# Two softmax attention layers: probabilities divided by their row sums on Pool before they are transposed

## The chip, the cores and the metric

The kernel is one program on one core of a Trainium2 chip. It computes a small hybrid network of eight layers on 1024 tokens. The metric is the device time of one execution in microseconds (us). Before the change three timed runs gave 1801.20, 1804.87 and 1806.67 us, median 1804.87. Engines are named as in the profile: PE (matrix products), DVE (vector), ACT (scalar functions), Pool (GpSimd) and SP (issues DMAs). PSUM is the memory that PE writes to, in eight banks of 512 columns; the program calls it `banks`.

## The reference

Eight layers add to a residual stream x of shape (4, 256, 256): 4 sequences of 256 tokens with 256 channels. Each reads a layer norm of x. The change touches the third layer (here "layer one" or kind `b`) and the fifth ("layer two", kind `c`), both softmax attention with 16 heads of 16 channels:

```python
# third layer: one key and value head for all, strict causal mask
scores = einsum('bhtd,bsd->bhts', q, k) / 4
attn = softmax(where(s < t, scores, -1e30))
attn = attn * any(mask, -1)            # token 0 sees nothing: its row is zero
out = einsum('bhts,bsd->bhtd', attn, v) @ Wo.T + bo
# fifth layer: keys and values from a latent of 64 channels, one per head, window mask
mask = (ki <= qi) & ((qi - ki < 128) | (ki < 16))
out = einsum('bhqk,bkhd->bqhd', softmax(where(mask, scores, min)), v) @ Wo
```

The other layers are linear attention, a ternary feed-forward layer (twice), a mixture of experts (twice) and a gated delta rule; nothing in them is changed.

## The kernel before

Each layer is a stage: a block in which every engine has its own instruction list, written out by hand, with a barrier of all engines at either end. Inside a stage the engines wait for each other by counting semaphores; the order on an engine is the order in which the code emits it. No scheduler moves anything.

`softmax_attention` (L611 on) runs once for each of the two layers. It first projects queries, keys and values (`jobs`, PE with ACT copying to `soft_q_t` and `soft_k_t`, DVE copying values to `soft_v_pad`, which Pool has cleared). Then it goes through 24 units. A group g is one sequence and one half of the heads (8 heads), and has three units: query tile 0 (128 queries, 128 keys) with all 8 heads, query tile 1 (128 queries, 256 keys) with heads 0, 2, 4, 6, and query tile 1 with heads 1, 3, 5, 7. Each unit has 1024 score columns, two PSUM banks. Its steps are:

- Pool spreads the keys of a group so that one product serves several heads (`soft_k_blocks`, L660): every 6 units in layer one, every 3 in layer two.
- PE writes the mask into two banks (L711, bf16) and adds the scores (L716); the banks of units alternate, so scores of unit u wait until the exponentials of u-2 are through.
- DVE takes the maximum of each row and head (`row_max`, L796) and from it the shift -max/4 (L798).
- ACT computes the exponentials into `soft_probs` (L850, one instruction for each head).
- PE transposes them with eight products (`turn`, L728, banks 4 and 5). DVE copies bank 4 to `soft_probs_t` (L805), ACT copies bank 5 (L858).
- PE multiplies the transposed probabilities with the values (L750, bank 6) and with a matrix of ones (L759, bank 7), which gives the row sums in the layout of the output.
- After three units DVE inverts the sums (L811), in layer one clears the column of token 0 (L813), and scales the output into `soft_out_t` (L814).

PE and DVE hold three units at once: PE emits scores of u, `turn` of u-2, values of u-3; DVE the maximum of u, the copy of u-2 and, each third time, the scaling; ACT the exponentials of u and the copy of u-2.

Of the kernel before, what the change touches and what calls it, by code (L numbers as in the profile page):

```python
# [15 lines left out]
ALU = mybir.AluOpType  # L16
# [24 lines left out]
def constant_table():  # L41
# [10 lines left out]
        "pair_ones": np.tile(np.arange(64)[None, :] // 16 % 3 == 0, (P, 1)),  # L52
# [3 lines left out]
        "row_all": np.ones((P, 2)),  # L56
# [556 lines left out]
def softmax_attention(nc, c, kind):  # L613
# [5 lines left out]
    KEY_HALVES = 2 if latent else 1  # L619
    units = []  # L620
# [3 lines left out]
    with ExitStack() as ctx:  # L624
# [6 lines left out]
        probs, probs_t = sb("probs", [P, 2, 1024]), sb("probs_t", [P, 2, 8, P])  # L631
        top, shift = sb("top", [P, 4, 8]), sb("shift", [P, 4, 8])
        recip = sb("recip", [P, 2, SEQ_LEN])
# [3 lines left out]
        pair_ones = c.const("pair_ones").rearrange("p (e n) -> p e n", e=2)  # L637

        with stage(nc, "own_dve", "proj_ready", "act_copied", "v_copied", "latent_ready", "latent_copied", "pads_cleared",
                   "masks_ready", "k_spread", "scores_ready", "shift_ready", "probs_ready", "probs_turned",  # L640
                   "turned_first", "turned_second", "values_ready", "values_scaled") as (
                block, own_dve, proj_ready, act_copied, v_copied, latent_ready, latent_copied, pads_cleared,
                masks_ready, k_spread, scores_ready, shift_ready, probs_ready, probs_turned,
                turned_first, turned_second, values_ready, values_scaled):
# [8 lines left out]
            def _(pool):  # L653
                pool.memset(v_pad[:, :, :, :, :], 0.0).then_inc(pads_cleared, 1)
                for g in range(KEY_HALVES * SEQS):
                    s, half = divmod(g, KEY_HALVES)
                    pool.wait_ge(act_copied, jobs.index((1, half, s // 2)) + 1)
                    if g >= 2:
                        pool.wait_ge(scores_ready, (6 // KEY_HALVES) * (g - 1))
                    pool.tensor_tensor(k_blocks[:, g % 2, :, :],  # L660
                                       k_t[:, half, s * 256:(s + 1) * 256].unsqueeze(1).to_broadcast([P, 4, SEQ_LEN]),
                                       spread(c.const("head4"), [P, 4, SEQ_LEN]), ALU.mult).then_inc(k_spread, 1)

            @block.tensor
            def _(pe):
# [54 lines left out]
                def turn(u):  # L720
                    pe.wait_ge(probs_ready, u + 1)
                    if u:
                        pe.wait_ge(turned_first, u)
                        pe.wait_ge(turned_second, u)
                    else:
                        pe.wait_ge(v_copied, SEQS)
                    for i in range(8):
                        ins = pe.transpose(ps[:, 4 + i // 4, (i % 4) * P:(i % 4 + 1) * P],  # L728
                                           probs[:, u % 2, i * P:(i + 1) * P], c.const("ident"))
                    ins.then_inc(probs_turned, 1)  # L730

                def values(u):
                    s, half, tt, heads = units[u]
                    g = u // 3
                    pe.wait_ge(turned_first, u + 1)
                    pe.wait_ge(turned_second, u + 1)
                    if u == 0:
                        pe.wait_ge(pads_cleared, 1)
                    if g and u % 3 == 0:
                        pe.wait_ge(values_scaled, g)  # L740
                    nk = tt + 1
                    for odd in range(2):
                        for kb in range(nk):
                            for pair in range(4):
                                head = 2 * pair + odd
                                if head not in heads:
                                    continue
                                strip = slice(32 * pair, 32 * pair + 32)
                                moving = probs_t[:, u % 2, heads.index(head) * nk + kb, :]
                                pe.matmul(ps[strip, 6, tt * P:(tt + 1) * P],  # L750
                                          v_pad[:, 2 * s + kb, 4 * half + pair, 2 * odd:2 * odd + 2, :], moving,
                                          start=(odd == 0 and kb == 0), stop=(odd == 1 and kb == nk - 1))
                            for pair in range(4):
                                head = 2 * pair + odd
                                if head not in heads:
                                    continue
                                strip = slice(32 * pair, 32 * pair + 32)
                                moving = probs_t[:, u % 2, heads.index(head) * nk + kb, :]
                                ins = pe.matmul(ps[strip, 7, tt * P:(tt + 1) * P], pair_ones[:, odd, :], moving,  # L759
                                                start=(odd == 0 and kb == 0), stop=(odd == 1 and kb == nk - 1))  # L760
                    ins.then_inc(values_ready, 1)

                for u in range(len(units) + 3):
                    if u < len(units):
                        scores(u)
                    if 2 <= u <= len(units) + 1:
                        turn(u - 2)
                    if u >= 3:
                        values(u - 3)

            @block.vector
            def _(dve):
                own = OwnResults(dve, own_dve)
# [16 lines left out]
                def row_max(u):  # L790
# [3 lines left out]
                    if u >= 4:  # L794
                        dve.wait_ge(probs_ready, u - 3)
# [1410 lines left out]
```

## Time and profile before

| | |
|---|---|
| median of the runs | 1804.87 us |
| profiled execution | 1793.43 us |
| its span, first to last instruction | 1791.6 us |
| mean granted clock of PE | 0.924 |
| PE busy | 1475.0 us, 82% of the span |
| DVE busy | 1171.8 us, 65% |
| ACT busy | 857.8 us, 48% |
| Pool busy | 238.7 us, 13% |
| layer one, first mask product to end of the last scaling | 115.27 to 219.45 us |
| layer two, the same | 281.21 to 387.23 us |

Busy shares are averages over stages of very different kind, and the two layers are 12% of the span; the rows further down are from these two stages, unless their heading says otherwise. A row of the time line has the start, the duration, the engine, the line, the operation with its output and inputs, how often it is repeated, and in brackets how long the engine stood idle ahead of it and which result ended that. A product of f32 operands is two instructions of PE, so counts of PE are twice those in the code, but for transposes.

### The profile page before, as it was taken

What the parts mean: (1) busy time and instruction counts of PE and PEld (TensorE: products, weight loads), DVE (VectorE), ACT (ScalarE), POOL (GpSimd) and SP (SyncE); (2) the same over time, 40 slices, a digit from 0 to 9 for tenths busy, and PEclk for the clock granted to TensorE, in tenths of its full rate; (3) what the DMA queues carried; (4) which work ended last, traced back from release to release, by engine and by line L of the source; (5) the groups of instructions that cost most, each with busy time, mean ns of one, the idle gap of its engine ahead of it and who ended that gap; (6) DMA issues with size and microseconds to landing.
All of it is one profiled execution on the core that took longest, in us unless ns stands there. A gap on an engine that the chain in (4) does not pass through costs nothing. (4 is left out here: it accounts for less than half of the span.)

```text
span 1791.6 us, 36593 instructions
## 1 busy us (share of the span) xinstructions
PE 1475.0 (82%) x14408; PEld 1088.6 (61%) x14408; DVE 1171.8 (65%) x2837; ACT 857.8 (48%) x2287; POOL 238.7 (13%) x164
## 2 busy tenths in 40 slices
PE   6688868875672699999999999999999999964674
PEld 6444544554562257767776777777677677763463
DVE  4557554764115668878877888887888788835412
ACT  1135414532140355756665576567566656732222
POOL 1110021102450011011101101110110111010533
PEclk9799979996895799999999999999999999987887
DMA  9100000004272121122022112212220221112246
GB/s 315 47 1 1 2 0 1 1 1 133 61 143 73 39 60 19 55 61 66 14 59 61 39 35 61 66 18 56 60 54 19 61 66 18 44 20 59 85 130 133
DMA packets 172310, 100.13 MB, mean 56 GB/s; under 512 B 112505, under 2 KB 164262, under 8 KB 169835
## 3 DMA queue, kind: packets, MB, share of 16 engines
q1 hardware_dynamic: 164459, 89.34, 18.1%
q0 software_dynamic: 7680, 8.44, 2.7%
q8 instruction: 115, 1.88, 0.4%
q14 instruction: 56, 0.46, 0.1%
HBM read 72.89 MB, written 29.07 MB: 57 GB/s over the span
## 5 line engine op out<-in xcount | busy, mean ns | idle before, releaser
L1925 DVE SCALAR_TENSOR_TENSOR gd_fm<-banks,gd_taps,gd_fm 128x1020 f32<-128x1020 f32 (+2 forms) x192 | 244.1, 1273 | 34.1 <-ACT gd_fm L1730 29.5
L1459 PE MATMUL banks<-normed_t,weights 128*128 128x512 f32 x512 | 240.4, 609 | 14.4 <-PEq L112 8.1
L1911 POOL TENSOR_TENSOR gd_att_t<-gd_gram_q,gd_decay 128x1024 f32<-128x1024 f32 x32 | 75.1, 2366 | 916.6 <-DVE gd_sol L2044 916.6
L1459 PEld LDWEIGHTS banks<-normed_t,weights 128*128 128x128 f32 x512 | 95.2, 194 | 109.8 <-issue 96.9
L332 PE MATMUL banks<-weights,normed_t 128*128 128x256 f32 (+2 forms) x704 | 152.6, 376 | 5.3 <-PEq L112 5.3
L332 PEld LDWEIGHTS banks<-weights,normed_t 128*128 128x128 f32 x704 | 131.9, 203 | 21.4 <-issue 6.7
L1735 ACT ACTIVATE gd_fm<-gd_fm 128x1024 f32<-128x1024 f32 x64 | 68.1, 1064 | 136.4 <-DVE gd_fm L1925 136.4
L850 ACT ACTIVATE soft_probs<-banks,soft_shift 128x128 f32<-128x128 f32 (+1 forms) x256 | 84.7, 430 | 98.5 <-DVE soft_shift L798 80.2
L1530 PE MATMUL banks<-gd_w_out_head,gd_spare 128*128 128x256 f32 x512 | 113.3, 379 | 2.6 <-ACT gd_spare L1834 2.6
L1730 ACT ACTIVATE gd_fm<-banks,gd_taps 128x1024 f32<-128x1024 f32 x64 | 71.0, 1109 | 91.0 <-PE banks L1459 90.6
L1530 PEld LDWEIGHTS banks<-gd_w_out_head,gd_spare 128*128 128x128 f32 x512 | 97.2, 190 | 22.1 <-issue 9.9
L1124 DVE SCALAR_TENSOR_TENSOR moe_tanh<-moe_tanh,banks 128x176 f32<-128x176 f32 (+1 forms) x48 | 19.1, 398 | 130.0 <-ACT moe_tanh L1096 130.0
L796 DVE TENSOR_REDUCE soft_top<-banks 128x4 f32<-128x1024 f32 (+1 forms) x48 | 58.6, 1222 | 53.8 <-PE banks L716 53.8
L223 PE MATMUL banks<-consts,normed 128*128 128x128 f32 x128 | 28.7, 418 | 76.4 <-DVE normed L214 76.4
L995 POOL DMA_INDIRECT queue_rows<-moe_sent,moe_to_row x64 | 62.5, 976 | 187.2 <-issue 96.3
L1619 PE MATMUL banks<-gd_z_behind,gd_cross 128*128 128x128 f32 x512 | 66.6, 279 | 19.5 <-ACT gd_z_behind L1774 19.5
L1619 PEld LDWEIGHTS banks<-gd_z_behind,gd_cross 128*128 128x128 f32 x512 | 62.1, 192 | 29.7 <-ACT gd_z_behind L1774 26.1
L1813 ACT ACTIVATE gd_spare<-gd_core 128x128 f32<-128x128 f32 x256 | 75.2, 297 | 7.2 <-DVE gd_core L2000 7.2
L728 PEld LDWEIGHTS banks<-consts,soft_probs 128*128 128x128 f32 x384 | 41.8, 142 | 60.4 <-ACT soft_probs L850 50.9
L223 PEld LDWEIGHTS banks<-consts,normed 128*128 128x128 f32 x128 | 25.7, 222 | 79.8 <-DVE normed L214 68.1
L1497 PE MATMUL banks<-gd_fm 128*128 128x512 f32 x128 | 70.1, 632 | 3.6 <-DVE gd_a_t L1977 3.6
L1965 DVE TENSOR_TENSOR_SCAN gd_decay<-gd_decay,rows 128x1024 f32<-128x1024 f32 x32 | 72.9, 2280 | 0.0
(274 smaller groups left out, 3294.2 us busy)
## 6 DMA issues: line engine op xcount, KB each, us to landing
gd_decay<-decay_rows SPq DMA_DIRECT2D x16, 1024.0 KB, 5.0
moe_w_gu<-in_expert_gu SPq DMA_DIRECT2D x32, 352.0 KB
weights<-in_qkvz SPq DMA_DIRECT2D x16, 512.0 KB, 3.7
moe_w_down<-in_expert_down SPq DMA_DIRECT2D x32, 176.0 KB
token_sums<-consts SPq DMA_DIRECT2D x4, 1152.0 KB, 11.5
queue_rows<-consts SPq DMA_DIRECT2D x2, 2064.0 KB, 12.0
moe_queue<-queue_rows SPq DMA_DIRECT2D x32, 129.0 KB, 2.8
moe_summed<-token_sums SPq DMA_DIRECT2D x16, 256.0 KB, 4.5
```

The lines of the kernel that those rows point to most:

```text
L332: ins = pe.matmul(out, act_t[:, k, tile * P:(tile + 1) * P], w[:, k, :], start=(k == 0), stop=(k == halves - 1))
L850: ins = act.activation(probs[:, u % 2, h * w:(h + 1) * w], flat[:, h * w:(h + 1) * w], ACT.Exp, scale=0.25, bias=shift[:, u % 4, h:h + 1])
L1459: ins = pe.matmul(ps[:, 4 + 2 * (b % 2) + n, :], w_qkv[:, kk, b * P:(b + 1) * P], c.normed_t[:, kk, n * 512:(n + 1) * 512], start=(kk == 0 ...
L1497: ins = pe.matmul(ps[:, bank, :], fm[:, K, 2 * s * P:(2 * s + 1) * P], fm[:, 0:2, s * SEQ_LEN:(s + 1) * SEQ_LEN], start=True, stop=True)
L1530: ins = pe.matmul(ps[:, t // 2, (t % 2) * DM:(t % 2 + 1) * DM], spare[:, v, t * P:(t + 1) * P], wo[:, v, :], start=(v == 0), stop=(v == 1))
L1619: ins = pe.matmul(four(bank)[:, s, :], left_of(s), right_of(s), start=True, stop=True)
L1730: act.activation(fm[:, b, :].rearrange("p (s n) -> p s n", n=SEQ_LEN), by_seq(4 + 2 * (b % 2)), ACT.Copy, scale=taps[:, h, b, TAPS - 1:TAP ...
L1735: act.activation(fm[:, b, :], fm[:, b, :], ACT.Silu).then_inc(silued, 1)
L1813: act.activation(spare[:, v, t * P:(t + 1) * P], core[:, v, t, :], ACT.Square, accum_out=sumsq[:, v, t:t + 1]).then_inc(core_squared, 1)
L1911: pool.tensor_tensor(att[:, v, :, :], gram_q[:, :, :], decay[:, v, :, :], ALU.mult).then_inc(att_ready, 1)
L1925: ins = dve.scalar_tensor_tensor(out=to[:, :, back:], in0=by_seq(4 + 2 * (b % 2))[:, :, 0:SEQ_LEN - back], scalar=taps[:, h, b, TAPS - 1 - ...
L1965: dve.tensor_tensor_scan(steps, steps, starts[:, :], 0.0, ALU.mult, ALU.add).then_inc(decay_ready, 1)
```

## The change

- ACT's exponentials also add up each row (`accum_out`, into `soft_total`). The products with ones, their constant and bank 7's sums go.
- DVE inverts the sums of a unit, 8 or 4 columns (`invert_totals`). In layer one it multiplies the result with a column that is 0 for token 0 and 1 else (`row_valid`). The inversion over 256 columns, the clearing and the scaling of a group go; the output is copied (`copy_values`).
- Pool multiplies the probabilities of the unit in place with the inverses (`normalise_probs`), ahead of the transposes. Its spreadings of keys now stand between these products.
- `soft_probs` and the small columns are four deep instead of two (`DEPTH`).
- DVE copies both banks of transposed probabilities in one instruction; ACT copies none. `soft_probs_t` holds a whole group, for each head the blocks (query tile 0, keys 0), (query tile 1, keys 0), (query tile 1, keys 1).
- PE multiplies values once for a group: for keys 0 both query tiles in one product of 256 columns. Banks 6 and 7 alternate between groups.
- `turn` now follows the scores by three units instead of two, and the values of a group come four units behind its last unit's place in the loop.

```diff
             def _(pool):
...
+                def normalise_probs(u):
+                    nh = len(units[u][3])
+                    mine = probs[:, u % DEPTH, :].rearrange("p (h n) -> p h n", h=nh)
+                    pool.wait_ge(recip_ready, u + 1)
+                    pool.tensor_tensor(mine, mine, spread(recip[:, u % DEPTH, 0:nh], [P, nh, 1024 // nh]),
+                                       ALU.mult).then_inc(normalised, 1)
+
+                per_spread = 6 // KEY_HALVES
+                spread_keys(0)
+                spread_keys(1)
+                for u in range(len(units)):
+                    normalise_probs(u)
+                    if u % per_spread == per_spread - 2 and u // per_spread + 2 < KEY_HALVES * SEQS:
+                        spread_keys(u // per_spread + 2)
...
                 def turn(u):
-                    pe.wait_ge(probs_ready, u + 1)
+                    pe.wait_ge(normalised, u + 1)
                     if u:
-                        pe.wait_ge(turned_first, u)
-                        pe.wait_ge(turned_second, u)
+                        pe.wait_ge(turned_copied, u)
...
+                def values(g):
+                    s, half = divmod(g, 2)
+                    pe.wait_ge(turned_copied, 3 * g + 3)
...
+                    for i, (odd, kb) in enumerate(((0, 0), (0, 1), (1, 1), (1, 0))):
+                        seen = slice(0, 2) if kb == 0 else slice(2, 3)
+                        for pair in range(4):
+                            ins = pe.matmul(ps[32 * pair:32 * pair + 32, 6 + g % 2, kb * P:SEQ_LEN],
+                                            v_pad[:, 2 * s + kb, 4 * half + pair, 2 * odd:2 * odd + 2, :],
+                                            probs_t[:, g % 2, 2 * pair + odd, seen, :], start=(i == 0), stop=(i == 3))
                     ins.then_inc(values_ready, 1)
 
-                for u in range(len(units) + 3):
+                for u in range(len(units) + 5):
                     if u < len(units):
                         scores(u)
-                    if 2 <= u <= len(units) + 1:
-                        turn(u - 2)
-                    if u >= 3:
-                        values(u - 3)
+                    if 3 <= u <= len(units) + 2:
+                        turn(u - 3)
+                    if u >= 4 and (u - 4) % 3 == 2:
+                        values((u - 4) // 3)
...
+                def invert_totals(u):
...
+                    dve.wait_ge(probs_ready, u + 1)
+                    if u >= DEPTH:
+                        dve.wait_ge(normalised, u - DEPTH + 1)
+                    if latent:
+                        dve.reciprocal(r, total[:, u % DEPTH, 0:nh]).then_inc(recip_ready, 1)
+                    else:
+                        dve.reciprocal(r, total[:, u % DEPTH, 0:nh]).then_inc(inverted, 1)
+                        dve.wait_ge(inverted, u + 1)
+                        dve.tensor_scalar(r, r, c.const("row_valid")[:, tt:tt + 1], None, ALU.mult).then_inc(recip_ready, 1)
...
-                    dve.tensor_copy(probs_t[:, u % 2, 0:4, :].rearrange("p h n -> p (h n)"), ps[:, 4, :]).then_inc(turned_first, 1)
+                    dve.tensor_copy(to, from_banks).then_inc(turned_copied, 1)
...
-                for u in range(len(units) + 3):
+                for u in range(len(units) + 5):
                     if u < len(units):
                         row_max(u)
-                    if 2 <= u <= len(units) + 1:
-                        copy_turned(u - 2)
-                    if u >= 3 and (u - 3) % 3 == 2:
-                        scale_values((u - 3) // 3)
+                    if 1 <= u <= len(units):
+                        invert_totals(u - 1)
+                    if 3 <= u <= len(units) + 2:
+                        copy_turned(u - 3)
+                    if u >= 4 and (u - 4) % 3 == 2:
+                        copy_values((u - 4) // 3)
...
+                        ins = act.activation(probs[:, u % DEPTH, h * w:(h + 1) * w], flat[:, h * w:(h + 1) * w],
+                                             ACT.Exp, scale=0.25, bias=shift[:, u % DEPTH, h:h + 1],
+                                             accum_out=total[:, u % DEPTH, h:h + 1])
                     ins.then_inc(probs_ready, 1)
...
-                    act.activation(probs_t[:, u % 2, 4:8, :].rearrange("p h n -> p (h n)"), ps[:, 5, :],
-                                   ACT.Copy).then_inc(turned_second, 1)
```

Three places show what moves. The first is PE in the middle of layer one, from the scores of a group's first unit on, before: mask (`soft_mask`), scores (`soft_k_blocks`), transposes (`consts`, the identity), values and, again with `consts`, the sums.

```order
L711 MATMUL banks<-soft_mask_0_3,soft_eye_3 128x512 [waits probs_ready,k_spread]
L711 MATMUL banks<-soft_mask_0_3,soft_eye_3 128x512
L716 MATMUL banks<-soft_k_blocks,soft_q_t 128x512 x2
L728 MATMUL banks<-consts,soft_probs 128x128 [waits turned_second,turned_first,probs_ready]
L728 MATMUL banks<-consts,soft_probs 128x128 x7
L750 MATMUL banks<-soft_probs_t,soft_v_pad 32x128 [waits values_scaled,turned_second,turned_first]
L750 MATMUL banks<-soft_probs_t,soft_v_pad 32x128 x3
L759 MATMUL banks<-soft_probs_t,consts 32x128 x4
L750 MATMUL banks<-soft_probs_t,soft_v_pad 32x128 x4
L759 MATMUL banks<-soft_probs_t,consts 32x128 x4
```

And now, at a group's first unit, with the one set of values for the group before last:

```order
L724 MATMUL banks<-soft_mask_0_3,soft_eye_3 128x512 [waits probs_ready,k_spread]
L724 MATMUL banks<-soft_mask_0_3,soft_eye_3 128x512
L729 MATMUL banks<-soft_k_blocks,soft_q_t 128x512 x2
L740 MATMUL banks<-consts,soft_probs 128x128 [waits turned_copied,normalised]
L740 MATMUL banks<-consts,soft_probs 128x128 x7
L754 MATMUL banks<-soft_probs_t,soft_v_pad 32x256 [waits values_copied,turned_copied]
L754 MATMUL banks<-soft_probs_t,soft_v_pad 32x256 x3
L754 MATMUL banks<-soft_probs_t,soft_v_pad 32x128 x8
L754 MATMUL banks<-soft_probs_t,soft_v_pad 32x256 x4
```

The 16 products of values and sums that stood in every unit are gone from two units of three, and the third has 16 without sums, half of them twice as wide. The transposes wait for Pool (`normalised`) instead of ACT.

The second place is DVE in the same layer, before, at the end of a group: maximum (`soft_top`), shift, copy of the transposed probabilities, inversion, clearing, scaling.

```order
L796 TENSOR_REDUCE soft_top<-banks 128x4 [waits probs_ready,scores_ready]
L798 TENSOR_SCALAR soft_shift<-soft_top 128x4 [waits own_dve]
L805 COPY soft_probs_t<-banks 128x512 [waits values_ready,probs_turned]
L811 RECIPROCAL soft_recip<-banks 128x256 [waits values_ready]
L813 MEMSET soft_recip 128x1 [waits own_dve]
L814 TENSOR_TENSOR soft_out_t<-banks,soft_recip 128x256 [waits own_dve]
```

And now:

```order
L791 TENSOR_REDUCE soft_top<-banks 128x8 [waits probs_ready,scores_ready]
L794 TENSOR_SCALAR soft_shift<-soft_top 128x8 [waits top_ready]
L807 RECIPROCAL soft_recip<-soft_total 128x4 [waits normalised,probs_ready]
L809 TENSOR_SCALAR soft_recip<-soft_recip,consts 128x4 [waits inverted]
L821 COPY soft_probs_t<-banks 128x8x128 [waits probs_turned]
L826 COPY soft_out_t<-banks 128x256 [waits values_ready]
```

The inversion has moved from the end of a group into each unit, between the shift and the copy, and waits for the exponentials; the copy is twice as long.

The third place is Pool in layer two, before, from the clearing of the padded values on:

```order
L654 MEMSET soft_v_pad 128x4096
L660 TENSOR_TENSOR soft_k_blocks<-soft_k_t,consts 128x1024 [waits act_copied] x2
L660 TENSOR_TENSOR soft_k_blocks<-soft_k_t,consts 128x1024 [waits scores_ready,act_copied] x6
```

And a piece from the middle of the same layer now:

```order
L658 TENSOR_TENSOR soft_k_blocks<-soft_k_t,consts 128x1024 [waits scores_ready,act_copied]
L666 TENSOR_TENSOR soft_probs<-soft_probs,soft_recip 128x1024 [waits recip_ready] x3
L658 TENSOR_TENSOR soft_k_blocks<-soft_k_t,consts 128x1024 [waits scores_ready,act_copied]
```

Where Pool had 8 products of 1024 columns in the layer it has 32, and a spreading of keys stands behind the normalisation of a group's second unit.

## Rows read from the trace of the kernel before

**Rows 1.** Stretches: length; busy PE, PEld, DVE, ACT, POOL (count); PEclk, DMA, GB/s.

```profile
330.00:384.00 54.00, 46.34 (x630) 28.08 (x634) 35.97 (x48) 28.61 (x79) 3.78 (x2) 1.00 0.01 2
288.00:290.00 2.00, 2.00 (x9) 1.10 (x6) 0.99 (x1) 0.01 (x1) 0.88 (x1) 0.50 0.00 0
```

**Rows 2.** Waits, 115 to 220 us: total us, times, longest.

```profile
PEld banks L728 <- ACT soft_probs L850: 24.9, 17, 2.0
PE banks L728 <- ACT soft_probs_t L858: 11.7, 11, 1.7
```

**Rows 3.** Time line of PE, one unit late in layer one.

```profile
204.68 1.06 PE L728 MATMUL banks<-consts,soft_probs 128*128 128x128 f32 x8 [1.23 <-ACT soft_probs_t L858]
205.67 0.43 PE L750 MATMUL banks<-soft_probs_t,soft_v_pad 128*32 128x128 f32 x8
205.91 0.40 PE L759 MATMUL banks<-soft_probs_t,consts 128*32 128x128 f32 x8
206.13 0.40 PE L750 MATMUL banks<-soft_probs_t,soft_v_pad 128*32 128x128 f32 x8
206.35 0.40 PE L759 MATMUL banks<-soft_probs_t,consts 128*32 128x128 f32 x8
206.68 0.61 PE L711 MATMUL banks<-soft_mask,soft_eye 128*128 128x512 bf16 x2
208.28 1.09 PE L728 MATMUL banks<-consts,soft_probs 128*128 128x128 f32 x8
```

**Rows 4.** Time line, PE and DVE: where the legs of both layers begin and end.

```profile
115.27 0.59 PE L711 MATMUL banks<-soft_mask,soft_eye 128*128 128x512 bf16 x2
122.26 1.10 PE L728 MATMUL banks<-consts,soft_probs 128*128 128x128 f32 x8
219.03 0.42 DVE L814 TENSOR_TENSOR soft_out_t<-banks,soft_recip 128x256 f32<-128x256 f32 x1
281.21 0.61 PE L711 MATMUL banks<-soft_mask,soft_eye 128*128 128x512 bf16 x2
288.90 1.97 PE L728 MATMUL banks<-consts,soft_probs 128*128 128x128 f32 x8
376.19 1.09 PE L728 MATMUL banks<-consts,soft_probs 128*128 128x128 f32 x8
386.81 0.42 DVE L814 TENSOR_TENSOR soft_out_t<-banks,soft_recip 128x256 f32<-128x256 f32 x1
```

**Rows 5.** Groups of DVE instructions: busy us, mean ns; idle before (whole span).

```profile
L805 DVE COPY soft_probs_t<-banks 128x512 f32<-128x512 f32 x48 | 33.0, 688 | 13.5 <-PE banks L728 13.5
L945 DVE RECIPROCAL moe_stat<-moe_stat 128x8 f32<-128x8 f32 x2 | 0.4, 203 | 0.1
```

**Rows 6.** Time line of ACT: exponentials in layer one; squares with sums at 681.

```profile
127.21 2.17 ACT L850 ACTIVATE soft_probs<-banks,soft_shift 128x128 f32<-128x128 f32 x8 [1.31 <-PE banks L728]
131.22 1.57 ACT L850 ACTIVATE soft_probs<-banks,soft_shift 128x256 f32<-128x256 f32 x4 [1.36 <-DVE soft_shift L798]
681.46 0.30 ACT L1813 ACTIVATE gd_spare<-gd_core 128x128 f32<-128x128 f32 x1
681.65 0.19 ACT L1813 ACTIVATION_READ_ACCUMULATOR gd_spare<-gd_core 128x1 f32 x1
681.75 0.30 ACT L1813 ACTIVATE gd_spare<-gd_core 128x128 f32<-128x128 f32 x1
```

**Rows 7.** Time line of DVE and Pool around a spreading of keys, layer one.

```profile
133.73 1.22 DVE L796 TENSOR_REDUCE soft_top<-banks 128x4 f32<-128x1024 f32 x1 [1.93 <-PE banks L716]
133.84 1.89 POOL L660 TENSOR_TENSOR soft_k_blocks<-soft_k_t,consts 128x1024 f32<-128x1024 f32 x1 [28.60 <-PE banks L716]
134.99 0.78 DVE L798 TENSOR_SCALAR soft_shift<-soft_top 128x4 f32<-128x4 f32 x1
139.77 0.17 DVE L798 TENSOR_SCALAR soft_shift<-soft_top 128x8 f32<-128x8 f32 x1
```

**Rows 8.** Groups of Pool's products: busy us, mean ns; idle before (whole span).

```profile
L660 POOL TENSOR_TENSOR soft_k_blocks<-soft_k_t,consts 128x1024 f32<-128x1024 f32 x12 | 22.8, 1899 | 126.5 <-PE banks L716 121.9 <-ACT soft_k_t L836 4.7
L1911 POOL TENSOR_TENSOR gd_att_t<-gd_gram_q,gd_decay 128x1024 f32<-128x1024 f32 x32 | 75.1, 2366 | 916.6 <-DVE gd_sol L2044 916.6
```

## The prediction made before the run

> **What bounds the kernel now.** I read the page first: the span is 1791.6 us, and no engine is busy all through it (PE 82%, DVE 65%). The change touches only the two softmax layers, so I read those stages by themselves. The busy times of a stretch show PE at 46.3 of 54 us at a granted clock of 1.00 (its upper level, 2.4 GHz) while Pool works for 3.8 us [rows 1]. So PE sets the pace, with holes. The waits of the first layer name the holes: the transposes of a unit wait 24.9 us for ACT's exponentials and 11.7 us for ACT's half of the copy of the unit before [rows 2]. ACT runs both jobs in one queue, and this is the ring that is closed before: exponentials, copy, transposes, exponentials. Last I read the time line of PE in one unit [rows 3]: transposes 0.99 us (204.68 to 205.67), values and sums 1.01 (to 206.68), scores with their mask 1.60 (to 208.28), together 3.60. Over the layer a unit takes more: from the first transposes at 122.26 to those of unit 21 at 208.28 there are 21 units in 86.0 us, 4.10 each; the second layer takes 87.3 (288.90 to 376.19) [rows 3, 4].
>
> I cut each layer in three legs [rows 3, 4]: from the first mask product to the first transposes (7.0 and 7.7 us), the 21 units (86.0 and 87.3), and the rest to the end of the last scaling (219.45 and 387.23, so 11.2 and 11.0). Sums: 104.2 and 106.0, together 210.2 us. Nothing overlaps a layer from outside, since a barrier stands at either end; what a layer gains, the kernel gains.
>
> **The change part by part.**
> *PE.* The four groups of eight instructions of a unit start 0.24 us apart or less [rows 3]; two of four were for the sums. Twelve groups in three units become four, two of them with twice the columns: two by 0.215 (the four groups take 0.86 of the 1.01) and two by 0.43, with 0.15 to start, 1.45 us for three units instead of 3.03. PE's sum for three units falls from 3 x 3.60 = 10.8 to 3 x 2.60 + 1.45 = 9.25. If the wide groups cost no more than narrow ones it is 1.0 instead of 1.45, if nothing overlaps in them 1.9; I keep 1.45, since columns set the time of the other products.
> *ACT* loses its copies (48 of them) and adds up the sums. A product with such a sum stands in the trace: activation at 681.46, read of the sum at 681.65, next activation at 681.75 [rows 6]. An operation that waits for nothing starts some 0.1 before the end of the one ahead, so the read costs 0.09 of its 0.19. Eight exponentials take 2.17 us, four 1.57 [rows 6], so 2.92 and 1.95 now. ACT has 6.8 us of work in three units and bounds nothing by itself.
> *DVE* takes one maximum (1.22 us), one shift (0.17), one inversion (0.20 for eight sums; 0.18 for four is an estimate from it), in the first layer one product with the row mask (0.17, as the shift), and one copy of 1024 columns. That copy isn't in the trace: 512 columns take 0.69, the maximum over the same two banks 1.22 [rows 5, 7]; I take 1.22 (bounds 1.2 and twice 0.69). With 0.03 for a wait for itself and overlaps of 0.09 that is 2.75 us in a unit of the first layer and 2.55 in one of the second. The inversion over 256 columns and the scaling of a group go, a copy of 0.42 stays (the length of the old scaling in [rows 4]).
> *Pool* normalises: 48 products of 1024 columns. The spreading of keys has the same shape, with one operand repeated along the row: 1.90 us; two full operands elsewhere: 2.37 [rows 8]. I take 1.90.
>
> **What Pool's work does to DVE.** [Rows 7] show it: Pool runs from 133.84 to 135.73, the shift that DVE starts at 134.99 ends at 135.77 and takes 0.78 instead of 0.17. The maximum at 133.73, which reads the banks, takes its 1.22 beside the same Pool product. So the shift (and by its form the row mask) waits until Pool is done, a reader of PSUM does not, and I take that the copy does not. The Trainium skill says so too (SBUF — State Buffer, Who interferes with whom): copies and products with scalars within SBUF can take a port pair that Pool shares, and the later one waits for the whole instruction. By that rule the change pays 7 us for it, without it nothing; the trace agrees with its 0.78.
>
> In a unit the normalisation starts right after the inversion; before DVE's next shift lie a copy and a maximum, some 2.4 us against 1.9 + 0.1. So Pool alone doesn't stall the shift. But where a spreading of keys follows in Pool's queue, Pool is busy for 3.8 us and the next shift waits some 1.5: in layer two once in three units, in layer one twice in all.
>
> **The sum.** A hand-over between engines I take as 0.1 us, an estimate (two engines released by the same products start 0.11 apart in [rows 7]).
> Layer one, three units: in two of them DVE is the ring, 2.75 + 0.1 to 0.2 = 2.9; in the third PE with values, 1.00 + 1.45 + 1.60 = 4.05. Together 9.85.
> Layer two, ring of three units: spreading ends, shift 0.17, hand-over 0.1, eight exponentials 2.92, 0.1, scores 1.58, 0.1, maximum and shift and inversion 1.51, 0.1, normalisation 1.89, next spreading 1.89: 10.36 us.
> The new order lags one unit more, so the middle leg has 20 units, 6.67 threes: 6.67 x 9.85 + 2 x 0.7 (half of each stall lies under PE's values) = 67.1, and 6.67 x 10.36 = 69.1.
> First leg: scores 1.58, 0.1, maximum and shift 1.42, 0.1, exponentials 2.92, 0.1; scores 2 run beside exponentials of unit 1 (1.95), 0.1, scores 3 1.58: 9.8 in each layer. Last leg: transposes 1.02, copy 1.22 and two hand-overs are 2.44, one of them 2.75 by DVE, so 7.6 for three units; then transposes, copy, values, copy 4.4: 12.0.
> New layers: 9.8 + 67.1 + 12.0 = 88.9 and 9.8 + 69.1 + 12.0 = 90.9, together 179.8. Gain 210.2 - 179.8 = 30.4.
> From it I take 4 us for the clock: the longer first leg leaves PE idle for 3 us as the old one did, and in the old second layer the clock fell after that to its lower level, 1.2 GHz (0.50 in 288 to 290) and the transposes took 1.97 instead of 1.10 [rows 1, 4]. My legs are at full clock; half clock for one set of transposes and one of scores costs 0.9 + 0.7, some 2 in each layer. Net 26.4.
> The profiled execution took 1793.43 us (span 1791.6), the median of the runs is 1804.87, 0.6% more. 1767.0 / 1793.43 x 1804.87 = 1778.
>
> The skill has a rule against such a move (GPSIMD Engine Reference, Architecture, Instruction dispatch): a product of two tensors on Pool costs some 2.5 cycles an element, since both operands share one read port. That is 1024 x 2.5 / 1.2 GHz = 2.13 us, an estimate from the page, and 0.24 more in each ring of layer two would take some 2 us off the gain. The trace shows 1.90 for this form, and that decides.
>
> **Rivals.**
> *The sums cost ACT more.* If each read costs all of its 0.19, eight exponentials take 3.67, the ring of layer two grows by 0.75 (5 us, and 2 in its ends), layer one loses 3: gain 16, 1789. For it: the trace has the read behind another function only. Against: its pitch there is plain.
> *Pool and DVE fall in step so that the shift hardly waits.* Then layer two runs at 2 x 2.7 + 4.05 = 9.45, 6 us less, layer one 1.4 less: gain 34, 1771. For it: the stall is 0.6 in [rows 7]; against: Pool's 3.8 us is longer than copy and maximum.
> *Pool also holds the copy.* Copy and normalisation then run one after the other, the ring of layer two grows by 1.2 (8 us), layer one by 5 in all: gain 13, 1792. Against: the maximum in [rows 7].
> *Slower: normalising on Pool sets the pace.* The shift of a unit, the inversion, Pool's product and the next shift are a ring as soon as the product is longer than copy and maximum (2.4 us): its length is the product plus 0.5. It decides against the change above 4.1 - 0.5 = 3.6 us. At twice the 1.90 the units take 4.3, with 10 spreadings of 1.9 in the ring as well: 48 x 0.2 + 19 = 27 us lost, 1832. For it: no row has a product in place on Pool with a new factor every 128 columns; against: 1.90 and 2.37 in [rows 8].
> *Nothing to be seen.* Two of the middle mishaps together, or PE at half clock in part of both layers, leave less than 5 us.
>
> **How the numbers follow.** A difference under 0.3% (5.4 us) can't be told from none here. Forecast 1778: 0.48 (its own range 1773 to 1784); sums dearer 0.15; shift free 0.17; copy held 0.08; nothing 0.06; slower 0.06. The first four are all faster by over 0.3%: 0.88; within 0.06; slower 0.06. The range runs from the free shift with a clock that costs nothing, 1766, to the held copy with 2 x 0.69 for its length, 1796.
>
> **What would show it.** PE instructions of values down from 1536 to 512 in both layers; Pool's normalisations at 1.9 us; shifts of layer two at 1.5 to 1.7 once in three units and 0.17 else; spreadings 10.4 us apart; layers of about 90 us from first mask to last copy; exponentials with a pitch 0.09 longer. I am wrong if the normalisations take over 2.4 us, if the copies of 1024 columns take more than 1.3 beside Pool, if the clock stays under full in the middle legs, or if the gain lies outside these two layers.

## The result, and the profile after

The changed kernel takes 1776.09 us (median of four runs, 1772.51 to 1776.94); the kernel before, timed beside it, takes 1803.39. The ratio is 0.9846, with a 95% interval of 0.9826 to 0.9865. The forecast was 1778.

The legs of both layers, from the time lines of PE and DVE after (start, us, engine, line, operation; in brackets the idle time ahead and what ended it); the rows of before are [rows 4]:

```profile
117.77 0.59 PE L724 MATMUL banks<-soft_mask,soft_eye 128*128 128x512 bf16 x2
127.39 1.09 PE L740 MATMUL banks<-consts,soft_probs 128*128 128x128 f32 x8
195.15 1.06 PE L740 MATMUL banks<-consts,soft_probs 128*128 128x128 f32 x8 [0.61 <-DVE soft_probs_t L821]
208.38 0.42 DVE L826 COPY soft_out_t<-banks 128x256 f32<-128x256 f32 x1 [1.63 <-PE banks L754]
...
266.98 0.60 PE L724 MATMUL banks<-soft_mask,soft_eye 128*128 128x512 bf16 x2
277.78 1.09 PE L740 MATMUL banks<-consts,soft_probs 128*128 128x128 f32 x8
344.65 1.06 PE L740 MATMUL banks<-consts,soft_probs 128*128 128x128 f32 x8 [0.34 <-DVE soft_probs_t L821]
357.16 0.42 DVE L826 COPY soft_out_t<-banks 128x256 f32<-128x256 f32 x1 [2.67 <-PE banks L754]
```

Layer one runs from 117.77 to 208.80, 91.0 us (104.2 before), layer two from 266.98 to 357.58, 90.6 (106.0): 28.6 us less. The stretch between the layers fell from 61.8 to 58.2 though nothing in it was changed; most of that is the clock, as shown below. The start of layer one is 2.5 us later. So layer two ends 29.7 us earlier (357.58 instead of 387.23). A layer's span is that of one profiled execution, and by its clock alone it can differ by 1 or 2 us, as the account of the clock further down shows.

The two profiled executions differ by only 16.5 us (1776.94 and 1793.43). The profile of before came from a run 7.8 us faster than the fastest timed one, and its unchanged later stages are some 13 us shorter than after's. The medians differ by 27.3. So the layers are compared by their spans in the traces, and whole kernels by their medians.

The groups that answer to [rows 5] and [rows 8], over the whole span after (busy us, mean ns; idle before):

```profile
L666 POOL TENSOR_TENSOR soft_probs<-soft_probs,soft_recip 128x1024 f32<-128x1024 f32 x48 | 90.9, 1894 | 79.5 <-DVE soft_recip L809 43.8 <-DVE soft_recip L805 35.6
L821 DVE COPY soft_probs_t<-banks 128x1024 f32<-128x1024 f32 x48 | 58.1, 1210 | 5.1 <-PE banks L740 5.1
L864 ACT ACTIVATION_READ_ACCUMULATOR soft_probs<-banks,soft_shift 128x1 f32 x256 | 54.0, 211 | 0.0
L754 PE MATMUL banks<-soft_probs_t,soft_v_pad 128*32 128x256 f32 x256 | 21.2, 404 | 2.6 <-DVE soft_probs_t L821 2.6
L754 PE MATMUL banks<-soft_probs_t,soft_v_pad 128*32 128x128 f32 x256 | 10.7, 287 | 0.0
```

Pool's normalisation costs 1.89 us, the long copy 1.21, and 512 instructions of values stand where 1536 of values and sums stood before. The read of a sum shows 211 ns, but the time line of ACT shows what it costs:

```profile
300.00 0.37 ACT L864 ACTIVATE soft_probs<-banks,soft_shift 128x128 f32<-128x128 f32 x1 [2.00 <-DVE soft_shift L794]
300.26 0.19 ACT L864 ACTIVATION_READ_ACCUMULATOR soft_probs<-banks,soft_shift 128x1 f32 x1
300.35 0.36 ACT L864 ACTIVATE soft_probs<-banks,soft_shift 128x128 f32<-128x128 f32 x1
```

The next exponential starts 0.09 us after the read started, and that is all that the read adds: instructions overlap, and a group's busy sum counts the overlap twice.

The time lines of Pool and DVE in layer two, for one unit that waits and one that doesn't:

```profile
296.19 1.89 POOL L666 TENSOR_TENSOR soft_probs<-soft_probs,soft_recip 128x1024 f32<-128x1024 f32 x1 [1.15 <-DVE soft_recip L805]
...
298.04 1.90 POOL L658 TENSOR_TENSOR soft_k_blocks<-soft_k_t,consts 128x1024 f32<-128x1024 f32 x1
298.38 1.58 DVE L794 TENSOR_SCALAR soft_shift<-soft_top 128x8 f32<-128x8 f32 x1
...
302.77 0.17 DVE L794 TENSOR_SCALAR soft_shift<-soft_top 128x4 f32<-128x4 f32 x1
...
308.11 1.89 POOL L658 TENSOR_TENSOR soft_k_blocks<-soft_k_t,consts 128x1024 f32<-128x1024 f32 x1
```

The shift that meets a spreading of keys takes 1.58 us and ends at 299.96, 0.02 behind the end of Pool's product; the next, without one, takes 0.17. In this stretch it happens once in three units. The spreadings stand 10.07 apart; in the middle of the layer before the change it was 12.6.

### The profile page after: what moved, and what is told of

It reads as the page before. It is cut to its first block and busy times, and to the rows that moved or that the text cites. A ratio compares the mean times of both kernels' runs of the same rounds, so it can differ in the third digit from the quotient of the medians.

```text
span 1775.2 us, 34801 instructions
## 1 busy us (share of the span) xinstructions
PE 1459.7 (82%) x13384; PEld 1070.7 (60%) x13384; DVE 1183.3 (67%) x2885; ACT 858.2 (48%) x2495; POOL 329.2 (19%) x212
## 5 line engine op out<-in xcount | busy, mean ns | idle before, releaser
L1461 PEld LDWEIGHTS banks<-normed_t,weights 128*128 128x128 f32 x512 | 95.5, 194 | 114.1 <-issue 100.3
L864 ACT ACTIVATE soft_probs<-banks,soft_shift 128x128 f32<-128x128 f32 (+1 forms) x256 | 104.0, 427 | 62.6 <-DVE soft_shift L794 62.0
L1126 DVE SCALAR_TENSOR_TENSOR moe_tanh<-moe_tanh,banks 128x176 f32<-128x176 f32 (+1 forms) x48 | 19.2, 399 | 131.5 <-ACT moe_tanh L1098 131.5
L666 POOL TENSOR_TENSOR soft_probs<-soft_probs,soft_recip 128x1024 f32<-128x1024 f32 x48 | 90.9, 1894 | 79.5 <-DVE soft_recip L809 43.8
L221 PEld LDWEIGHTS banks<-consts,normed 128*128 128x128 f32 x128 | 25.8, 222 | 78.4 <-DVE normed L212 67.1
L237 ACT ACTIVATE normed_t<-banks 128x512 f32<-128x512 f32 x24 | 13.0, 594 | 122.4 <-PE banks L221 122.4
## 6 DMA issues: line engine op xcount, KB each, us to landing
queue_rows<-consts SPq DMA_DIRECT2D x2, 2064.0 KB, 12.6
```

Of the source, the lines that this page charges most:

```text
L666: pool.tensor_tensor(mine, mine, spread(recip[:, u % DEPTH, 0:nh], [P, nh, 1024 // nh]), ALU.mult).then_inc(normalised, 1)
L864: ins = act.activation(probs[:, u % DEPTH, h * w:(h + 1) * w], flat[:, h * w:(h + 1) * w], ACT.Exp, scale=0.25, bias=shift[:, u % DEPTH, h ...
L1461: ins = pe.matmul(ps[:, 4 + 2 * (b % 2) + n, :], w_qkv[:, kk, b * P:(b + 1) * P], c.normed_t[:, kk, n * 512:(n + 1) * 512], start=(kk == 0 ...
```

## The experiments

The theory: the gain comes from the ring of exponentials, copy and transposes on ACT's queue being broken, and less from the products for sums; Pool's normalisation is nearly free except where it holds the shift. Layer spans are from one trace of each kernel, as above. The median of the kernel before was 1803.39 beside the changed kernel, 1802.58 beside the next four and 1800.85 beside the last four. The ratios are those on record and not exactly the quotients of these medians.

| | median us | ratio to before (95%) | layer one | layer two |
|---|---|---|---|---|
| before | 1803.39, 1802.58, 1800.85 | 1 | 104.2 | 106.0 |
| changed kernel | 1776.09 | 0.9846 (0.9826 to 0.9865) | 91.0 | 90.6 |
| maximum negated | 1759.09 | 0.9753 (0.9710 to 0.9797) | 87.0 | 85.3 |
| ACT copies half | 1764.02 | 0.9789 (0.9773 to 0.9806) | 84.6 | 87.1 |
| both | 1757.28 | 0.9748 (0.9732 to 0.9765) | 84.4 | 83.2 |
| Pool's product twice | 1816.79 | 1.0070 (1.0053 to 1.0087) | 114.4 | 112.3 |
| normalised on DVE | 1813.39 | 1.0086 (1.0054 to 1.0118) | 111.6 | 106.2 |
| before, no sums | 1796.31 | 0.9975 (0.9951 to 0.9999) | 101.4 | 102.5 |
| before, one copy on DVE | 1790.72 | 0.9947 (0.9928 to 0.9967) | 98.2 | 100.3 |
| before, both of these | 1782.82 | 0.9908 (0.9869 to 0.9947) | 94.1 | 95.3 |

**1. Take away what the shift waits in.** The maximum is written negated, and the 1/4 is folded into a constant of the key spreading, so DVE has no shift.

```diff
-        "head4": row % 64 // HD == np.arange(4)[None, :],
+        "head4": 0.25 * (row % 64 // HD == np.arange(4)[None, :]),
...
-                    dve.reduce_max(top[...], ps[...], AX).then_inc(top_ready, 1)
-                    dve.tensor_scalar(shift[...], top[...], -0.25, None, ALU.mult).then_inc(shift_ready, 1)
+                    dve.reduce_max(shift[...], ps[...], AX, negate=True).then_inc(shift_ready, 1)
...
-                                             ACT.Exp, scale=0.25, ...
+                                             ACT.Exp, scale=1.0, ...
```

> The changed kernel without its shifts: the maximum is written with its sign turned and serves as the bias, and the factor 1/4 sits in the constant that spreads the keys. Nothing on DVE is then of the kind that stands still while Pool works, in layer two at all, in layer one but for the row mask. Theory (in layer two the shift that waits behind Pool's two products closes the ring of three units, in layer one DVE's queue): layer two from 90.6 to about 83 us, layer one from 91.0 to about 86, the kernel 11 to 13 us under the changed one. Rival (the gain came from fewer products of PE, and the stalls lie beside PE's work): under 2 us.

Layers of 87.0 and 85.3 (86 and 83 were expected), 9.3 us less than the changed kernel. The median falls by 17, more than the layers explain, but its four runs lie between 1751.25 and 1767.94, so the rest isn't read as an effect. Time lines of DVE, Pool and ACT of this kernel around a spreading in layer two:

```profile
299.15 1.90 POOL L658 TENSOR_TENSOR soft_k_blocks<-soft_k_t,consts 128x1024 f32<-128x1024 f32 x1
299.71 0.17 DVE L802 RECIPROCAL soft_recip<-soft_total 128x4 f32<-128x4 f32 x1
299.80 1.19 DVE L818 COPY soft_probs_t<-banks 128x1024 f32<-128x1024 f32 x1
299.83 0.37 ACT L861 ACTIVATE soft_probs<-banks,soft_shift 128x128 f32<-128x128 f32 x1 [0.72 <-DVE soft_shift L791]
...
308.38 1.90 POOL L658 TENSOR_TENSOR soft_k_blocks<-soft_k_t,consts 128x1024 f32<-128x1024 f32 x1
```

The exponentials start while Pool spreads (299.83, the spreading lasts to 301.05), and the spreadings stand 9.23 apart instead of 10.07. So the stall was a real price of normalising on Pool, and more than the rival's 2 us. The inversion and the copy from PSUM run beside Pool at their normal length (0.17 and 1.19). But the 9.3 us aren't the price of the wait alone: the edit takes away the shift itself too, 0.17 us in each unit, and this run doesn't separate the two. In layer one the row mask remains, and its mean for four columns rises to 0.37 us (0.23 in the changed kernel).

**2. Give ACT its half of the copy back,** ahead of the exponentials three units on, where it needn't wait for them; DVE copies the other bank only.

```diff
...
                 for u, (s, half, tt, heads) in enumerate(units):
+                    if u >= 3:
+                        copy_second(u - 3)
                     act.wait_ge(shift_ready, u + 1)
...
```

> The changed kernel with the copy of the transposed probabilities divided again: DVE copies one bank, ACT the other, ahead of the exponentials of the newest unit. Theory: DVE's ring of a unit without values shrinks from 2.9 to 2.4 us and PE with 2.6 takes its place: layer one from 91.0 to about 87, layer two, whose ring holds no copy, from 90.6 to about 88.5; 6 us in all. Rival (one copy on DVE was the gain, because ACT's queue was the ring): 5 us or more slower.

84.6 and 87.1: 9.9 us less, where 6 were expected. ACT's time line in layer two:

```profile
300.65 0.60 ACT L869 ACTIVATE soft_probs_t<-banks 128x512 f32<-128x512 f32 x1
302.53 0.37 ACT L881 ACTIVATE soft_probs<-banks,soft_shift 128x128 f32<-128x128 f32 x1 [1.28 <-DVE soft_shift L805]
```

The copy lies in time in which ACT would wait for the shift anyway (1.28 us are still left). So having the whole copy on DVE was no part of the gain by itself; what counted was that ACT's copy no longer stands between exponentials and transposes.

**3. Both together,** the best version.

> Both edits, no shifts and the divided copy. Theory: PE alone is left, 9.25 us for three units: layers of about 83 us each, 15 to 16 us under the changed kernel. Rival (each edit only uncovers the other's wait): no more than the better of the two alone.

84.4 and 83.2, 14.0 us less than the changed kernel: near what was expected, and less than the sum of the two (19.2), since PE becomes the bound. In the median it can't be told from the first experiment (1757.28 and 1759.09); that it is the best version rests on the layers. Busy times of this kernel, stretches of 75 us in layer one and 65 in layer two (PE, PEld, DVE, ACT, Pool; then the granted clock):

```profile
120.00:195.00 75.00, 71.13 (x540) 35.75 (x540) 53.37 (x100) 62.83 (x269) 49.15 (x26) 0.95 0.00 1
270.00:335.00 65.00, 62.96 (x512) 32.55 (x510) 41.77 (x70) 57.66 (x246) 51.17 (x28) 1.00 0.01 2
```

PE is busy 95 and 97% of the time, DVE 71 and 64%.

**4. Is Pool far from the bound?** Each normalisation is issued twice, the extra one into a spare tile.

```diff
...
+                    pool.tensor_tensor(twice[...], mine, spread(recip[...], ...), ALU.mult)
                     pool.tensor_tensor(mine, mine, spread(recip[...], ...), ALU.mult).then_inc(normalised, 1)
```

> The changed kernel with Pool's product of each unit made twice, the first time into a tile that nobody reads: 3.8 us of Pool in a unit. Theory (Pool closes a ring with the shift when its work is longer than copy and maximum, 2.4 us; the unit then takes Pool's work plus 0.5): 4.3 us for a unit, layer one about 108, layer two, with a spreading in every third, about 115, the kernel 40 us over the changed one and some 13 us over the one before. Rival (the shift waits at most once for the product that runs, then goes in between the two): some 15 us over the changed one.

114.4 and 112.3 (some 108 and 115 were expected): slower than the changed kernel by 41 us in the median and than the one before by 14, as the theory had it. The group of the shift, and a time line of Pool and DVE in layer two:

```profile
L799 DVE TENSOR_SCALAR soft_shift<-soft_top 128x4 f32<-128x4 f32 x32 | 42.4, 1326 | 1.1
```

```profile
339.31 1.90 POOL L669 TENSOR_TENSOR soft_twice<-soft_probs,soft_recip 128x1024 f32<-128x1024 f32 x1
339.88 1.35 DVE L799 TENSOR_SCALAR soft_shift<-soft_top 128x4 f32<-128x4 f32 x1
...
341.16 1.90 POOL L671 TENSOR_TENSOR soft_probs<-soft_probs,soft_recip 128x1024 f32<-128x1024 f32 x1
```

Now most shifts are held until a product of Pool ends (mean 1.33 us for four columns, 0.19 without the extra product). As the rival of this experiment has it, the shift slips in between two products of Pool, but that doesn't keep the cost down to its 15 us: in layer one the normalisations start 4.19 to 4.22 us apart (153.46 and 157.66, say) where no spreading stands between, near the theory's 4.3, and in layer two Pool works without a break. So the prediction's slow rival is real at 3.8 us of Pool a unit; at 1.89 the change stays below it.

**5. Is Pool needed?** The same normalisation on DVE, behind the inversion.

```diff
-                    pool.tensor_tensor(mine, mine, spread(recip[...], ...), ALU.mult).then_inc(normalised, 1)
+                    dve.tensor_tensor(mine, mine, spread(recip[...], ...), ALU.mult).then_inc(normalised, 1)
```

> The changed kernel with the normalisation on DVE, behind the inversion, and Pool only spreading keys. Theory: DVE's ring of a unit grows by the product's 1.2 us to 3.9 to 4.1: layer one from 91.0 to about 107, layer two to about 103, so 28 us over the changed kernel: no gain over the one before. Rival (the wait for Pool is the dearer thing, DVE has room at 67% of the span): faster than the changed kernel.

111.6 and 106.2, where about 107 and 103 were expected: all of the gain is lost. DVE's product takes 1.23 us, less than Pool's 1.89, and yet the layers grow. Busy times in layer one, columns as above:

```profile
120.00:200.00 80.00, 58.62 (x410) 28.52 (x410) 74.96 (x117) 44.98 (x215) 4.09 (x2) 0.94 0.00 1
```

DVE is busy for 74.96 of 80 us, PE for 58.62. Pool's 1.89 is the slower instruction on the emptier engine.

**6 to 8. From the kernel before,** its parts. In 6 the products with ones go and DVE inverts a constant in their place, so the output isn't divided by the row sums; 7 puts the whole copy on DVE; 8 does both, and its output isn't divided either.

```diff
-                                ins = pe.matmul(ps[strip, 7, tt * P:(tt + 1) * P], pair_ones[:, odd, :], moving, ...
...
-                    dve.tensor_copy(probs_t[:, u % 2, 0:4, :]..., ps[:, 4, :]).then_inc(turned_first, 1)
+                    dve.tensor_copy(probs_t[:, u % 2, :, :]..., ps[:, 4:6, :]...).then_inc(turned_first, 1)
...
-                    act.activation(probs_t[:, u % 2, 4:8, :]..., ps[:, 5, :], ACT.Copy).then_inc(turned_second, 1)
```

> The kernel before without the products for the sums; DVE inverts a constant of ones instead, so the output is not normalised. Only PE's work shrinks, by 0.43 us in each unit. Theory (before, ACT's queue of exponentials and copies is the ring in most units, PE in one of three): 4 us less in each layer, 8 us under the kernel before. Rival (PE's number of products set the pace): 0.43 x 48, some 20 us less, most of the change's gain.

> The kernel before with one edit: DVE copies both banks of transposed probabilities in one instruction, ACT none. Theory (ACT's queue is the ring before): 7 us less in each layer, 14 us under the kernel before, half of the change's gain without any product less. Rival (PE's products): nothing, or slower by the 0.5 us that DVE's copy takes longer.

> Both edits on the kernel before: one copy on DVE and no products for the sums (a constant of ones is inverted, so the output is not normalised). Theory: the two add up, PE and DVE are left: layers of about 92 and 94 us, 23 us under the kernel before, close to the changed kernel, whose normalisation on Pool then costs about nothing. Rival: Pool's stalls of the shift cost the changed kernel much, and this one is 8 us or more under it.

The layers lose 6.3 us without the sums, 11.7 with one copy, 20.8 with both. The medians lose 4.5, 10.1 and 18.0, where 8, 14 and 23 were expected: less each time, but in the order of the theory. In both measures the two edits together bring more than their sum (20.8 against 18.0, and 18.0 against 14.6), as if each uncovered the other; but the difference of some 3 us is within what the intervals leave open. Waits in layer one (us in total, times, longest), without the sums, over 125 to 215 us:

```profile
PEld banks L728 <- ACT soft_probs L842: 35.1, 23, 2.4
PE banks L728 <- ACT soft_probs_t L850: 16.5, 15, 1.9
```

and with one copy on DVE, over 125 to 210 us:

```profile
PEld banks L727 <- ACT soft_probs L849: 9.8, 13, 0.8
```

Without the sums much of the time that PE saves comes back as longer waits for ACT (24.9 and 11.7 in [rows 2]). With ACT's copy gone the second wait is gone and the first falls to 9.8. Whichever edit is made first, the copy's share is the larger one (11.7 or 14.5 us, the sums' 6.3 or 9.1), so the queue of ACT is the larger part. The rest of the change's 28.6, 7.8 us, is what everything else brings (values once a group, sums on ACT, the group's inversion, the extra unit of lag), less what the held shift costs; these runs don't separate it.

## Why the prediction was right

**The mechanism held step by step.** The ring on ACT opened; Pool's normalisation took 1.894 us (forecast 1.90), the copy 1.21 (1.22), a set of values 1.44 on PE's time line (1.45), an exponential's pitch grew by 0.09, and in the steady part the shift was held once in three units of layer two and twice in layer one, for 1.53 to 1.58. The Trainium skill (SBUF — State Buffer, Who interferes with whom) says that a product with a scalar can be held for the whole of Pool's instruction and a reduction never; the trace agrees for both (1.58 and 1.22).

**Layer one, 91.0 against 88.9 and 2 for the clock.** First leg 9.6 (9.8), 20 units 67.8 (67.1), last leg 13.7 (12.0). The maxima of one group show the middle (time line of DVE):

```profile
171.99 1.23 DVE L791 TENSOR_REDUCE soft_top<-banks 128x4 f32<-128x1024 f32 x1 [1.15 <-ACT soft_probs L864]
...
174.84 1.21 DVE L791 TENSOR_REDUCE soft_top<-banks 128x4 f32<-128x1024 f32 x1
...
177.68 1.23 DVE L791 TENSOR_REDUCE soft_top<-banks 128x8 f32<-128x1024 f32 x1
...
182.03 1.23 DVE L791 TENSOR_REDUCE soft_top<-banks 128x4 f32<-128x1024 f32 x1 [1.12 <-PE banks L729]
```

Two units of 2.85 and 2.84 (forecast 2.9), and 4.35 where 4.05 stood: that term had PE's work and no hand-overs between DVE and PE.

**Layer two, 90.6 against 90.9 and 2.** First leg 10.8 (9.8), 20 units 66.9 (69.1), last 12.9 (12.0). The ring was 10.07, not 10.36: from the end of the spreading (299.94) to the first exponential (300.00) is 0.06 us. The sum had 0.27, a whole shift of 0.17 and a hand-over, as if the shift started when Pool let go; it ends there. Five threes of units ran in this ring and not all 6.67, since Pool's loop has six spreadings; the units at the ends took about as long (9.5 us for the first three, 7.0 for the last two).

**The clock: 4 us in size, other places.** Stretches of two us after, with columns as in [rows 1] (0.50 or 1.00 is the granted clock), and then the time line of PE where it shows:

```profile
198.00:200.00 2.00, 2.00 (x12) 1.67 (x16) 0.47 (x3) 0.30 (x2) 1.80 (x2) 0.50 0.03 8
210.00:212.00 2.00, 2.00 (x11) 1.77 (x10) 0.53 (x1) 0.00 (x0) 2.00 (x3) 1.00 0.03 8
274.00:276.00 2.00, 2.00 (x5) 0.51 (x4) 0.00 (x0) 0.89 (x4) 1.27 (x1) 0.50 0.00 0
356.00:358.00 2.00, 1.11 (x16) 0.23 (x5) 0.42 (x1) 0.00 (x0) 0.00 (x0) 0.50 0.00 0
```

```profile
123.89 0.60 PE L724 MATMUL banks<-soft_mask,soft_eye 128*128 128x512 bf16 x2 [2.87 <-ACT soft_probs L864]
...
197.96 1.94 PE L740 MATMUL banks<-consts,soft_probs 128*128 128x128 f32 x8 [1.75 <-DVE soft_probs_t L821]
199.83 2.17 PE L754 MATMUL banks<-soft_probs_t,soft_v_pad 128*32 128x256 f32 x32
...
209.47 2.83 PE L330 MATMUL banks<-weights,soft_out_t 128*128 128x256 f32 x12 [1.15 <-PEq L110]
...
273.12 1.04 PE L724 MATMUL banks<-soft_mask,soft_eye 128*128 128x512 bf16 x2 [2.87 <-ACT soft_probs L864]
274.08 2.08 PE L729 MATMUL banks<-soft_k_blocks,soft_q_t 64*128 64x512 f32 x4
...
354.54 2.56 PE L754 MATMUL banks<-soft_probs_t,soft_v_pad 128*32 128x256 f32 x32 [1.31 <-DVE soft_probs_t L821]
```

Layer one's first leg cost nothing. Its last leg lost 1.5 (1.94 for 1.06, 2.17 for 1.51), layer two's first leg 1.5 (mask 1.04 and 0.70 for 0.60, scores 2.08 for 1.13) and its last leg 1.05 (2.56 for 1.51): 4.1 us. A charge that comes out right over places that weren't foreseen is partly luck. Its ground was misread too: PE was idle for 2.87 us in the new first legs, and the old ones, which the prediction calls as long, had 2.14.

**What the forecast didn't have: the 3.6 us between the layers.** Before, DVE inverted 256 columns and scaled them after the last values, PE stood idle for 3.06 us, and 14 products at the lower level followed in 6.17 us, from the time lines and windows of before:

```profile
217.11 1.76 DVE L811 RECIPROCAL soft_recip<-banks 128x256 f32<-128x256 f32 x1 [1.22 <-PE banks L759]
220.10 6.17 PE L332 MATMUL banks<-weights,soft_out_t 128*128 128x256 f32 x14 [3.06 <-PEq L112]
...
387.88 7.15 PE L332 MATMUL banks<-weights,soft_out_t 128*128 128x256 f32 x32 [2.94 <-PEq L112]
```

```profile
220.00:222.00 2.00, 1.90 (x5) 1.57 (x6) 0.00 (x0) 0.00 (x0) 1.92 (x2) 0.50 0.03 8
```

Now only a copy of 0.42 follows, PE is idle for 1.15 and keeps its upper level (1.00 in 210 to 212): 12 products in 2.83. All 32 products of this stage took 10.06 us before and 7.14 now, 2.9 of the 3.6; two later groups of products in this stretch moved by 1.7 us each, one up and one down. The removed inversion was costed for DVE, not for the stage behind the barrier.

The other traces bear this out, but not as a rule. After layer one the 32 products took 7.14 or 7.15 us in all six kernels with the idle time of 1.15, and 10.06, 9.78, 7.14 and 10.07 in the four with 3.06. After layer two the two main traces show the reverse: before, 32 products took 7.15 after 2.94 idle us (the last line of the time line above), and in the changed kernel the clock was already down ahead of the barrier (0.50 in 356 to 358) and was still down behind it:

```profile
358.24 3.32 PE L330 MATMUL banks<-weights,soft_out_t 128*128 128x256 f32 x7 [1.13 <-PEq L110]
```

There the 32 take 8.83, which gives back 1.7 us behind the end of layer two. With the stretch between the layers the gain by the end of layer two is 32.2, less 2.5 for the later start; 3.6 of it lie outside the two layers, where the prediction put nothing.

Against 26.4 (in the profile's time) stand 28.6 in the layers, and against a forecast of 1778 a median of 1776.09. The layers came out by the forecast mechanism. That the medians agree within 2 us is more than the forecast could know: the unforeseen 3.6 us, the 2.5 us of the later start and the clock of unchanged stages are each as large as that.

Two slips in the prediction touch a rival only. In the price of the slow one, 48 x 0.2 + 19 is 28.6 and not 27, and eight spreadings stand in Pool's loops (six in layer two, two in layer one), not ten; with eight it is 24.8, and 1830 in place of 1832.

## What to carry to other kernels

Where one engine's queue holds both ends of a ring, take the queue apart before counting products: 11.7 us of the two layers came from moving one copy, 6.3 from leaving out half of the products behind each set of transposes. Work moved to an idle engine is to be costed by what it holds as well; here Pool's 90.9 us were for the most part hidden, and an instruction of 0.17 us on DVE paid for them by waiting, until it was folded away. At the end of a stage, what stands between the last product and the barrier can also change the clock at which the next stage starts: 2.9 us here after layer one, though after layer two a gap of 2.94 us did no harm.

## What the runs showed of the hardware

- The inversion, a DVE instruction within SBUF, takes 0.17 us beside Pool (299.71 in experiment 1); the shift and, by its mean of 0.51 us for four columns in experiment 4, the product with the row mask (0.23 in the changed kernel) are held.
- Two products of Pool back to back let a waiting shift in between them: in experiment 4 it ends at 341.23, with the next product on Pool since 341.16.
- PE stood idle for 2.87 us in the first leg of either layer; the clock stayed up in layer one (mask 0.60, transposes 1.09) and fell in layer two (scores 2.08). Before, with 2.14 us in either layer, it went the same way (transposes 1.10 and 1.97 in [rows 4]). What tells the two apart is open.
